# GIN neighbour sums on one Trainium2 core: float32r pieces of the features against the edge counts

### Which function is being tuned?

```python
h = _layernorm(x)
for l in range(4):
    agg = h + segment_sum(h[src], dst, num_segments=3125)
    z = relu(_bn(agg @ W1[l] + b1[l], ...))      # 256 -> 512
    z = z @ W2[l] + b2[l]                         # 512 -> 256
    z = _bn(z, ...)
    h = z if l == 3 else relu(z)
x = x + h
```

### What was edited?

The features `h` are kept as two float32r arrays, `high` and `low`: ScalarE writes `high` (a copy into a float32r tile, which rounds), VectorE writes the difference as `low`. Each float32 matmul of the neighbour sum becomes two float32r matmuls, one for each piece, on the same counts read as float32r. Each tile of counts gets one zero column (`PC` = 126), so a part is 378 or 252 columns wide. Counts up to 4096 are exact in this form. For larger ones the strip that counts the edges by target is kept as a 26th group of columns; from it a list of nodes is made once, in the first layer's `gin_up` (`many_loads`, `many_slots`, `many_gathers`, `many_rests`), and every part of every layer gets one more product, of the gathered feature rows of these nodes (`choose_rows`) with the rests of their counts. With the inputs here this product adds nothing, but it is always carried out.

Two arrays go (`z2`, the second buffers of `w1` and `w2`), so `gin_down` writes into `z1` and waits for both halves, `w1` is loaded in `gin_down` and `w2` in `gin_up`. The array `g.border`, used in other layers, becomes uint8.

```diff
-        acc = st0.sb("acc", [P, T, D])
-        ring = st0.sb("ring", [128, UNITS_HELD, 3, UNIT * P])
+        high = st0.sb("high", [P, T, D], F32R)
+        low = st0.sb("low", [P, T, D], F32R)
+        ring = st0.sb("ring", [128, UNITS_HELD, 3, UNIT * PC])
...
+                    def norm(i, j):
+                        v.wait_ge(split, t + 1)
+                        v.tensor_scalar(full[:, j, :], x[:, at(t, D)], ...).then_inc(normed, 1)
+                    def take_low(i, j):
+                        v.wait_ge(rounded, t + 1)
+                        v.tensor_tensor(lows[:, at(t, D)], full[:, j, :], highs[:, at(t, D)].bitcast(F32), ALU.subtract).then_inc(split, 1)
+                    in_turns(v, (norm, 0), (take_low, 2))
...
+                            act.wait_ge(normed, i * GRP + (j + 1))
+                            act.activation(highs[:, at(i * GRP + j, D)], full[:, j, :], ACT.Copy).then_inc(rounded, 1)
...
+def many_loads(act, s, adj, many):
+    act.dma_start(s.degrees, adj[:, 0:P, T * PC:T * PC + P].rearrange("t p c -> p t c")).then_inc(s.degrees_in, 16)
+    act.wait_ge(s.key_ready, 1)
+    act.dma_start(many.keys, s.key[:]).then_inc(s.key_out, 16)
+    act.wait_ge(s.key_out, 16)
+    act.dma_start(s.key_row, many.keys.rearrange("(o p) t -> o (p t)", o=1)).then_inc(s.key_in, 16)
+def many_gathers(pool, s, adj, many):
...
+    pool.wait_ge(s.rows_ready, 1)
+    for t in (*range(T - GRP, T), *range(T - GRP)):
+        pool.indirect_dma_start(out=s.counts[:, t * PC:(t + 1) * PC], ..., in_=rows, ...).then_inc(s.counts_in[t // GRP], 16)
+def many_slots(v, q, s, many):
+    v.wait_ge(s.degrees_in, 16)
+    q.then(v.tensor_reduce(s.degree[:], by_node, AX.X, ALU.add))
+    v.scalar_tensor_tensor(s.key[:], s.degree[:], float(EXACT), many.node1[:], ALU.is_ge, ALU.mult).then_inc(s.key_ready, 1)
+    v.wait_ge(s.key_in, 16)
+    q.then(v.max(s.best[:, 0:8], s.key_row))
+    q.then(v.match_replace(s.key_left, s.best[:, 0:8], s.key_row, 0.0))
+    q.then(v.max(s.best[:, 8:16], s.key_left))
...
+    v.sem_inc(s.slots_ready, 1)
+    v.wait_ge(s.slots_out, 1)
...
+    v.tensor_copy(s.rows[:], s.rows_f[:]).then_inc(s.rows_ready, 1)
+def many_rests(v, q, s, many, rest_ready):
+    for i in (GRP - 1, *range(GRP - 1)):
+        v.wait_ge(s.counts_in[i], s.counts_before[i] + 16 * GRP)
...
+        q.then(v.tensor_scalar(s.top, s.counts[:, cols].bitcast(I32), KEEP_TOP, None, ALU.bitwise_and))
+        v.tensor_tensor(rest[:, cols], s.counts[:, cols], s.top.bitcast(F32), ALU.subtract).then_inc(rest_ready, 1)
...
 # gin_up, VectorE
+                for t in range(T):
+                    if t >= 4:
+                        v.wait_ge(rows_summed, t - 3)
+                    v.tensor_scalar(chosen[:, t % 4, :], many.key_of[0:P, :], many.node1[:, t:t + 1], None, ALU.is_equal).then_inc(chosen_ready, 1)
+                v.wait_ge(rows_rounded, 1)
+                v.tensor_tensor(rows[SLOTS:, :], found[SLOTS:, 0:D], rows[SLOTS:, :].bitcast(F32), ALU.subtract).then_inc(rows_ready, 1)
+                if layer == 0:
+                    many_rests(v, q, s, many, rest_ready)
...
 # gin_up, TensorE, add_neighbours
                             for k in range(KD):
-                                mm = pe.matmul(sums[h][k][:, 0:n * P]..., acc[:, t, k * 128:(k + 1) * 128],
-                                               ring[0:P, q, 0:n, c * P:(c + 1) * P], start=(t == 0), stop=(t == T - 1))
+                                for piece in (high, low):
+                                    mm = pe.matmul(sums[h][k][:, 0:n * PC]..., piece[:, t, k * 128:(k + 1) * 128],
+                                                   counts, start=(t == 0 and piece is high), stop=False)
                         mm.then_inc(used, 1)
+                    if isinstance(i, int) and i == h == 0:
+                        choose_rows()
+                    if layer == 0:
+                        pe.wait_ge(rest_ready, i + 2)
+                    for k in range(KD):
+                        mm = pe.matmul(sums[h][k][:, 0:n * PC], rows[:, k * 128:(k + 1) * 128],
+                                       rest[:, bass.ds(i * (GRP * PC) + PARTS[h][0] * PC, n * PC)], start=False, stop=True)
+                    mm.then_inc(summed, 1)
+                def choose_rows():
+                    if layer == 0:
+                        pe.wait_ge(s.slots_ready, 1)
...
+                    for t in range(T):
+                        pe.wait_ge(chosen_ready, t + 1)
+                        for piece in (high, low):
+                            mm = pe.matmul(found[:, 0:D], chosen[:, t % 4, :], piece[:, t, :], ...)
+                        mm.then_inc(rows_summed, 1)
+                    pe.wait_ge(rows_ready, 1)
...
 # gin_down, VectorE
-                            v.wait_ge(z_done, (i * 2 + h) * KD + d + 1)
-                            v.tensor_scalar(z2f[:, nodes(i, h, d * N)], ...
+                            v.wait_ge(z_done, (i * 2 + h) * KD + KD)
+                            v.tensor_scalar(z1f[:, nodes(i, h, d * N)], ...
...
 # gin_back, ScalarE (not in the last layer) and VectorE
+                        act.wait_ge(turned, i * GRP + j + 1 + GRP)
+                        act.activation(highs[:, at(i * GRP + j, D)], tp[j][:, 0:D], ACT.Copy).then_inc(rounded, 1)
...
+                    for_parts_ahead(act, norm, round_tiles)
...
-                            v.tensor_copy(tile, tp[j][:, 0:D]).then_inc(put, 1)
+                            v.wait_ge(rounded, i * GRP + j + 1)
+                            v.tensor_tensor(lows[:, tile], tp[j][:, 0:D], highs[:, tile].bitcast(F32), ALU.subtract).then_inc(put, 1)
...
 # adjacency_steps and adjacency_counts, VectorE
+                q.then(v.scalar_tensor_tensor(below[:], hi_s[:], -float(T + 1), inside[:], ALU.add, ALU.mult))
+                q.mark(v.tensor_scalar(tile_s[:], below[:], float(T + 1), None, ALU.add))
...
+                    v.tensor_tensor(far[:, k:k + QUAD, MAIN:], numbers[:, 0:STRIP]..., tile_s[...]..., ALU.is_equal).then_inc(hot_ready, 1)
                     for n in range(QUAD):
-                        v.tensor_scalar(far[:, k + n, :], numbers[:], far_s[:, bass.ds(s + n, 1)], None, ALU.is_equal).then_inc(hot_ready, 1)
+                        v.tensor_scalar(far[:, k + n, 0:MAIN], numbers[:, 0:MAIN], far_s[:, bass.ds(s + n, 1)], None, ALU.is_equal).then_inc(hot_ready, 1)
...
+                pool.memset(tile[:], 0.0).then_inc(blank, 1)
...
-        g.border = sb("border", [128, RUN + 1])
+        g.border = sb("border", [128, RUN + 1], U8)
```

More of the change, by code:

```diff
@@ L637, in gin @@
                 bias, gamma, beta = (cols[:, layer % 2, n, :] for n in range(3))
-                gin_up(nc, g, A, layer, L, F1, acc, adj, ring, (w1, w2, cols), z1, bias, gamma, beta, scale, shift)
-                gin_down(nc, g, layer, F1, z1, z2, w2[:, layer % 2, :, :], bias, gamma, beta, scale, shift)
-                gin_back(nc, g, layer == L - 1, layer, F1, z2, scale, shift, acc)
+                gin_up(nc, g, A, layer, L, F1, high, low, many, adj, ring, w1, w2, cols, z1, bias, gamma, beta, scale, shift)
@@ new lines, in gin, with __init__, find_many @@
+                gin_down(nc, g, A, layer, L, F1, z1, w1, w2, bias, gamma, beta, scale, shift)
+                gin_back(nc, g, layer == L - 1, layer, F1, z1, scale, shift, high, low)
+class Many:
+    def __init__(self, st):
+        self.key_of = st.sb("key_of", [128, 128])
+        self.node1 = st.sb("node1", [P, T])
+        self.rest = st.sb("rest", [128, T, PC], F32R)
+        self.keys = st.dram("keys", (P, T))
+def find_many(st, g, adj, many, z1, banks):
+    s = Core()
+    room = z1[:].rearrange("p f n -> p (f n)")
+    s.degrees = room[0:P, 0:T * P].rearrange("p (t c) -> p t c", c=P)
+    s.key_row, s.key_left = room[0:1, N:2 * N], room[0:1, 2 * N:3 * N]
+    s.counts = room[:, 2 * N:2 * N + T * PC]
+    s.top = room[:, N - GRP * PC:N].bitcast(I32)
+    s.degree = st.sb("degree", [P, T])
+    s.key = st.sb("key", [P, T])
+    s.ones = st.sb("ones", [1, 128])
+    s.best = st.sb("best", [1, 16])
+    s.slots = st.sb("slots", [1, 128])
+    s.node = st.sb("node", [128, 1])
+    s.tile_i = st.sb("tile_i", [128, 1], I32)
+    s.tile_f = st.sb("tile_f", [128, 1])
+    s.in_tile = st.sb("in_tile", [128, 1])
+    s.below = st.sb("below", [128, 1])
+    s.steps = st.sb("steps", [128, T])
+    s.rows_f = st.sb("rows_f", [128, T])
+    s.rows = st.sb("row_list", [128, T], I32)
+    s.spread, s.turned = banks
+    s.made, s.degrees_in, s.key_ready, s.key_out, s.key_in, s.slots_ready, s.slots_out, s.rows_ready = (
+        st.sem(n) for n in ("made", "degrees_in", "key_ready", "key_out", "key_in", "slots_ready", "slots_out", "rows_listed"))
+    s.counts_in, s.counts_before = st.gathers(GRP, GRP)
+    return s
@@ L693, in norm_affine, with gin_up @@
     q.then(v.tensor_tensor(shift, beta, shift, ALU.subtract))
-def gin_up(nc, g, A, layer, L, F1, acc, adj, ring, weights, z1, bias, gamma, beta, scale, shift):
```

(13 more changed lines are left out.)

185 lines of the change are left out of this document (124 added, 61 removed).

### What did one profiled run look like?

One profiled execution on the slowest core, in us unless ns is written; L12 is line 12 of the kernel. 1 busy time (PEld: TensorE's weight loads), 2 busy tenths in 40 slices (PEclk: granted clock), 3 DMA queues, 4 the chain that ended last, 5 costly groups with the idle time before them and its releaser, 6 DMA issues. The chain is left out here.

```text
span 6100.3 us, 67993 instructions
## 1 busy us (share of the span) xinstructions
PE 4133.5 (68%) x18035; PEld 2854.1 (47%) x18037; DVE 2879.9 (47%) x6624; ACT 906.2 (15%) x1972; POOL 1614.8 (26%) x1518
## 2 busy tenths in 40 slices
PE   0647585484843676766898999989936835457539
PEld 0414353243412454533566766667635723235437
DVE  4627655324858875687102011020141256376658
ACT  0200000121000012137102021020212310000012
POOL 2571561115766610100000000000012157436300
PEclk9768797555966997898998999989958967678759
DMA  3362794333657940013532433324222225535300
GB/s 115 107 179 79 232 308 155 90 86 112 172 177 225 347 134 16 4 63 168 177 124 72 137 101 106 124 62 140 69 78 72 66 71 166 150 97 158 109 27 21
DMA packets 509395, 746.50 MB, mean 122 GB/s; under 512 B 70527, under 2 KB 394267, under 8 KB 504694
## 3 DMA queue, kind: packets, MB, share of 16 engines
q1 hardware_dynamic: 355355, 501.01, 25.6%
q0 software_dynamic: 81376, 175.99, 10.6%
q10 hardware_dynamic: 72434, 66.75, 3.2%
HBM read 590.76 MB, written 152.48 MB: 122 GB/s over the span
## 5 line engine op out<-in xcount | busy, mean ns | idle before, releaser
L754 PE MATMUL gin_up_sums<-gin_ring,gin_acc 125*128 125x250 f32 (+1 forms) x4000 | 1069.1, 427 | 23.5 <-ACTq L787 23.5
L754 PEld LDWEIGHTS gin_up_sums<-gin_ring,gin_acc 125*128 125x128 f32 x4000 | 755.5, 189 | 331.5 <-ACTq L787 24.5
L736 DVE BATCH_NORM_STATS2 gin_up_stat<-gin_mlp_z x160 | 77.8, 486 | 1160.0 <-ACT gin_mlp_z L784 1160.0
L2320 POOL IOTA two_seats_pid<- 125x1 f32 x1 | 0.1, 138 | 1615.7 <-ACTq L2317 1615.7
L2917 PE MATMUL loops_sum_part<-loops_ring_rows,loops_sum_hot 128*125 x832 | 226.4, 439 | 85.5 <-DVE loops_ring_rows L1314 81.4
L3273 PE MATMUL adj_counts_part<-adj_counts_far,adj_counts_low 128*128 128x325 bf16 x1032 | 208.6, 336 | 103.7 <-DVE adj_counts_far L3254 43.4
L2917 PE MATMUL edge_sum_part<-edge_ring_rows,edge_sum_hot 128*125 x832 | 215.2, 406 | 85.0 <-DVE edge_sum_hot L1715 71.4
L2989 POOL DMA_INDIRECT edge_edge_held<-edge_table,src_e x204 | 222.3, 1090 | 108.1 <-issue 59.8
L2917 PEld LDWEIGHTS loops_sum_part<-loops_ring_rows,loops_sum_hot 128*125 128x125 f32 x832 | 174.9, 213 | 136.7 <-issue 94.2
L1051 PE MATMUL gat_logits_found<-gat_logits_hot,gat_logits_pieces 125*104 125x400 bf16 x768 | 162.9, 357 | 110.4 <-issue 95.7
L2917 PE MATMUL gat_sum_part<-gat_ring_rows,gat_sum_hot 128*125 x832 | 216.2, 414 | 26.6 <-issue 14.9
(11 more groups left out here) (811 smaller groups left out, 7775.8 us busy)
## 6 DMA issues: line engine op xcount, KB each, us to landing
gin_ring<-gin_adj SPq DMA_DIRECT2D x100, 937.5 KB, 4.8
gin_ring<-gin_adj SPq DMA_DIRECT2D x100, 625.0 KB, 3.9
edge_sum_own<-edge_attr_in SPq DMA_DIRECT2D x97, 512.0 KB
gin_adj<-adj_counts_tile SPq DMA_DIRECT2D x25, 1562.5 KB
gat_sum_ef<-edge_attr_t_in SPq DMA_DIRECT2D x128, 256.0 KB
pre<-edge_edge_held ACTq DMA_DIRECT2D x204, 128.0 KB
edge_ring_rows<-pre SPq DMA_DIRECT2D x51, 512.0 KB
pre<-gat_gat_held ACTq DMA_DIRECT2D x144, 128.0 KB
```

The costliest lines, as they stand in the source:

```text
L736: v.bn_stats(statf[:, bass.ds(i * 12 + (h * 6 + f * UNITS * 6), 6)], z1f[:, nodes(i, h, f * N)]).then_inc(stats, 1)
L754: mm = pe.matmul(sums[h][k][:, 0:n * P].rearrange("p (t n) -> p t n", n=P), acc[:, t, k * 128:(k + 1) * 128], ring[0:P, q, 0:n, c * P:(c + ...
L2320: pool.iota(pid[:], pattern=[[0, 1]], base=0, channel_multiplier=1, allow_small_or_imprecise_dtypes=True).then_inc(made, 1)
```

### How fast was the old version?

| what | value |
|---|---|
| median of 3 runs | 5771.32 us (5745.54 to 5786.05) |
| span of the profiled execution | 6100.3 us |
| PE busy in it | 4133.5 us (68%) |
| PEld busy | 2854.1 us (47%) |
| DVE busy | 2879.9 us (47%) |
| ACT busy | 906.2 us (15%) |
| POOL busy | 1614.8 us (26%) |
| mean DMA rate | 122 GB/s |

### Did it help?

Run time went down by 6.3%.

The changed kernel takes 5422.27 us (median of 4 runs, 5409.81 to 5425.08) against 5766.83 us before (4 runs, 5745.54 to 5786.05): a ratio of 0.9374, interval 0.9355 to 0.9393. The forecast was 5383 us, range 5320 to 5560. In a second set of runs it took 5422.94 us against 5789.75, ratio 0.9363 (0.9326 to 0.9401). The median of the kernel after repeats to 1 us; that of the kernel before moves by 23 us between the two sets, so the gain is 345 to 367 us.

A forecast was written before the change was run, and what follows sets the result against it. `gin_up`, four times, was taken as bound by TensorE alone. Terms -504 + 11 + 32 + 30 + 10 + 9 + 4 + 20 = -388 us take 5771 to 5383 us; range 5320 to 5560.

The forecast's parts named there:

- carrying the difference one to one: Whole kernel: saving in the profiled span (6100 to about 5712 us) taken unscaled to plain time, 5771 to 5383 us.
- The neighbour sum: In `gin_up`: 4000 records at 0.162 us (wide) and 0.112 us (narrow), 548 us against 1052, -504 us.
- One pass instead of four: TensorE's neighbour sum: float32 makes four passes over the columns, float32r needs one, so 378 columns take 0.162 us.
- Rival 1: TensorE's float32r records: weight loads stop hiding, every record costs 0.188 us; 5607 us, or 5554 if only two-tile parts suffer; chance 8%.
- Rival 2: Narrow parts of the neighbour sum: 252-column float32r matmul costs a whole float32 one, 0.422 us; +244, 6015 us; chance 10%.
- rival 3: Neighbour sum: float32r is no faster than a float32 record; +155, 5926 us; chance 5%.
- Counts keep up: Ring loads in `gin_up`: 8.06 MB per 36 us body, 222 GB/s against 371 GB/s seen; no wait expected.
- The list, first layer: First `gin_up`: making the list of nodes and gathering leaves TensorE idle 28 us plus 2 for the clock; +30 us (15 to 55).
- `choose_rows`: Behind the first part of each layer's `gin_up`: 8 us a layer, +32 us in four layers (26 to 52).
- extra product: In `gin_up`: 80 more records, half at each width, all on the path; +11 us.
- adjacency: Adjacency and count stages: more VectorE work, half of it showing; +9 us with both (2 to 21).
- `gin_back`: Three layers: ScalarE copies and VectorE's subtraction lengthen a body from 3.19 to 4.5 us; +20 us (9 to 39).

The follow-up runs named there:

- experiment 1: Kernel before plus a last stage running only TensorE matmul streams by type and width; float32r 0.1735 us a record at 378 columns, bfloat16 0.160, float32 two of 0.3175.
- experiment 4: Changed kernel without the list of nodes, chosen rows and extra product for counts above 4096; 5331.80 us, ratio 0.9218 to the kernel before.
- The streams: Rows of 48 matmul records each in a last stage added to the kernel before, in two runs; float32r 0.1735 us at 378 columns, bfloat16 0.160.
- experiment 3: Changed kernel without the low-piece products of the neighbour sum, all counts still loaded; 5140.7 us, one run.
- experiment 6: Changed kernel with degrees summed by GpSimd while counts are made, and slots spread sooner by TensorE; 5389.62 us, 33.3 less than the changed kernel beside it.
- experiment 2: Kernel before with other streams in an added last stage, varying widths, weight columns and depth; float32r 0.111 us at 192 columns, 0.147 at 320, 0.203 at 448.

### Why the forecast held, and where it was off

The kernel before in the run of experiment 1 gives a second trace of it, whose span without the added stage, 5783 us, is close to the plain time. In it VectorE begins the adjacency at 2376.99 us and the layer after GIN at 4279.10; in the changed kernel at 2375.63 and 3915.68:

```profile
2376.99 0.54 DVE L3163 CAST adj_steps_first<-adj_steps_first_i 1x391 f32<-1x391 int32 x1 [2.24 <-DMA adj_steps_first_i<-dst_by_place_in]
...
4279.10 0.06 DVE L579 MEMSET two_norm_eps<- 125x1 f32 x1 [0.96 <-PEq L178]
...
3915.68 0.06 DVE L584 MEMSET two_norm_eps<- 125x1 f32 x1 [0.97 <-PEq L183]
```

That is 1902.1 against 1540.1 us, **-362 us**, and the stages outside differ by 5 us in all. So carrying the difference one to one from the long profiled execution was right: its extra 329 us lay outside GIN. From TensorE's first record of the adjacency to its last of GIN both traces of the kernel before take 1900 us.

- **The neighbour sum** was the step that was off in size, not in kind. The measured paces give 2000 x 0.1750 + 2000 x 0.1194 = 589 us against the 548 forecast: -463 instead of -504, a gain outside the bounds that I had given (-517 to -486). By the stages without the exact part (experiment 4) it is -469: from TensorE's first record of `gin_up` to its first of `gin_down`, the four layers take 786.8 us there and 1255.4 before. The 6 us between lie in tails that I did not trace. The record's bounds, bfloat16 below and float32 above, were right; taking the bfloat16 end with at most 7 ns was the mistake. The streams show float32r at 9 to 16 ns over its cycles (17 to 18 in the kernel's wide records) where bfloat16 has 2.5. What makes this difference is open: neither weights, depth, form, bank nor transfers changed it.
- **One pass instead of four** was inferred from what float32 costs and what float32r must hold. The streams bear out the pace, one cycle a column and 16 ns: 0.1735 us against 2 x 0.3175. What a pass multiplies, no run shows.
- **Rival 1** (loads stop hiding) was closer than its 8% says. The load's price is 0.111 us, not the 0.188 of its duration, and a narrow record of 252 columns takes 0.1165 to 0.119: a part of fewer than some 240 columns would have begun to pay for loads (an estimate: 0.111 us less 11.5 ns, at 2.4 GHz; the widths tried nearest are 192 and 252). **Rival 2** and **rival 3** fall: 252 and 256 columns keep about the pace of 378, and nothing costs a float32 record. The 6015 us of rival 2 were some 62 too low, since the 50 records of `choose_rows` in each layer have 256 columns and would have cost 0.31 us more each.
- **Counts keep up**: right. No wait of TensorE for the ring shows in the changed kernel's GIN, nor in the later layers of experiment 3, which drew 343 GB/s.
- **The list, first layer**: +46 against +30 (its `gin_up` against the mean of the others, 205.9). The step that failed is "degrees in, 10 us": 31.2. The reduction took 5.80 instead of 3.5; `max` and its like 3.4 each, as taken. Gathers came every 1.25 us and not 1.75, which gave some back. The two waits are 38.5 us where the forecast had 28; of the other 7.6 nearly 3 are the chosen rows at the lower clock, for which the forecast had 2. Experiment 6 bears the cause out: with the transfer, its reduction and the writing of the key out of this stage, 35.5 us went.
- **`choose_rows`** was put at 8 us a layer and is about 7 (in the second layer 6.98 us pass from its first record, at 3106.20, to the extra product); the **extra product** at 11, and at the measured paces it is 12. All that is exact in `gin_up` is 86 us by the stages of experiment 4 (91 in the medians), against 73.
- **`gin_in`** +8.4 against +10, **adjacency** +1.3 and +2.7 against +9 (its sum took 0.12 us a quad where 0.2 less 0.06 is 0.14, which makes +10): in the counts VectorE worked 22.5 us longer, 266.2 instead of 243.7, but its waits for TensorE fell from 62.2 us to 42.2, so nearly all of it was hidden. **`gin_down`** and **`gin_back`** together +8.5 against +24: the copies on ScalarE, the transposes and VectorE's subtractions overlap, so a body grew by 0.3 us and not by 1.3.

In sum, from the stages: -469 for the neighbour sum, +86 for the exact part, +8.4, +4.0 and +8.5 for the small stages are the -362 of the traces. Against -388 that is +35, +13 and -22. So the total lies 26 us off and not 48 only because the small stages were priced too high, which is luck and no merit of the reading.

### What carries over to other kernels?

Where a float32 operand can be given exactly as two float32r pieces and the other as one, two products of one record each replace one product of two, and the stream's time falls to 0.56 (1052 to 589 us here), so long as each record has at least some 240 columns (the estimate above) to hide its 0.111 us weight load; price a record at its columns at 2.4 GHz plus some 15 ns. That counts up to 4096 are exact in float32r is the kernel's own assumption (`EXACT`); no run here shows where it ends. Ask what the exactness around the trick costs: here the guard for rare large counts took back 91 us, over a third of it for loading and reducing values that had been in SBUF a stage before. Start a chain of small steps a stage earlier than the stage that needs it.

### What was not expected of the hardware?

- 1.56 MB in pieces of 500 bytes took 31.2 us from issue to landing, beside transfers of the ring: 50 GB/s, where the ring's own transfers reached 343 GB/s (experiment 3). The DMA engines were not full in this time (share 0.63, 171 GB/s in all), so whether the small pieces or the company of the ring held it back is open.
- A float32r record costs 9 to 16 ns over its columns in the streams, most at 378 (16) and 448 (16), less at 512 (14), 252 (11.5) and 126 with few weights (9).
- With weights of 128 columns, float32r data of 64 to 192 columns all cost 0.111 to 0.112 us a record.
- In experiment 2 the granted clock fell from 1.00 to 0.50 at 5867.5 us, behind 11 us of records of 126 columns (with 64 or 32 columns of weights, then with 64 rows of depth) in which the trace shows no gap of TensorE.
